# Keys loaded and projected first, filler products between score steps, the projection's bias moved to GpSimd, gates ahead of batch 1's projection

## The diff under test

The context and the key half of the weights are loaded first, the value half on its own later, and batch 0's keys are projected ahead of its normalized input's transposes. On VectorE the low part of these keys is taken between batch 0's deviation and its normalization. Batch 0's values are projected ahead of the scores, and batch 1's layer-1 values (`v11`) in the feed-forward part. In layer 0, `keep_busy(12)` follows eight score-only steps and `keep_busy(8)` two; in layer 1 three more steps get one. The projection's bias is no longer a product of one row by ones: GpSimd adds it to `xr`. The transposes of up's weight move between the last steps of layer 0's attention, and batch 0's first gates, ups and hidden rows go ahead of batch 1's projection. The declarations and some unchanged lines are left out.

```diff
         qb = sb("qb", [P, 2])
-        pb = sb("pb", [1, C])
-        one_row = sb("one_row", [1, P])
+        pb = sb("pb", [P, C])
         b1 = sb("b1", [P, C])
...
 
-            def tokens(name, xT, w, rows, col, bias=None):
+            def tokens(name, xT, w, rows, col):
 
...
                 for t in range(T):
-                    if bias is not None:
-                        nc.tensor.matmul(bank_of(name)[:, t * C:(t + 1) * C], one_row[:, :], bias[:, :],
-                                         start=True, stop=False)
                     for c in range(2):
...
                                                 xT[0:rows[c], c, t * P:(t + 1) * P], w[0:rows[c], c, col:col + C],
-                                                start=(c == 0 and bias is None), stop=(c == 1))
+                                                start=(c == 0), stop=(c == 1))
                 filled(last, name)
...
                 pe.wait_ge(sem("loaded_pj"), 16)
-                pe.wait_ge(sem("loaded_pb"), 16)
-                pe.wait_ge(sem("one_row_set"), 1)
                 wait_read(pe, f"OX{b}")
-                tokens(f"PJ{b}", yT[b], w_pj, (P, P), 0, pb)
+                tokens(f"PJ{b}", yT[b], w_pj, (P, P), 0)
 
...
             pe.wait_ge(sem("ident_ready"), 2)
-            keep_busy(64)
-            pe.wait_ge(sem("P_y0"), T)
-            transpose32("PX0", y[0])
+            keep_busy(32)
             pe.wait_ge(sem("ctx_ones"), B)
-            pe.wait_ge(sem("loaded_kv0"), 32)
+            pe.wait_ge(sem("loaded_k0"), 32)
             pe.wait_ge(sem("loaded_ctx0"), 16)
             features("k00", w_kv0, ctxT[0], (CK + 1, CK))
+            keep_busy(24)
+            pe.wait_ge(sem("P_y0"), T)
+            transpose32("PX0", y[0])
             pe.wait_ge(sem("loaded_q0"), 16)
...
             features("q01", w_q0, yT[1], (P, P))
-            for n in range(3):
-                attend(0, n)
+            pe.wait_ge(sem("loaded_v0"), 16)
             tokens("v00", ctxT[0], w_kv0, (CK + 1, CK), C)
-            attend(0, 3)
+            for n in range(4):
+                attend(0, n)
+                keep_busy(12)
             tokens("v01", ctxT[1], w_kv0, (CK + 1, CK), C)
-            for n in range(4, 9):
+            for n in range(4, 8):
                 attend(0, n)
+                keep_busy(12)
+            attend(0, 8)
             pe.wait_ge(sem("loaded_kv1"), 16)
...
                 attend(0, n)
-            tokens("v11", ctxT[1], w_kv1, (CK, CK), C)
+                if n < 11:
+                    keep_busy(8)
             for n, p, k in ((13, 0, 0), (14, 0, 1), (15, 1, 0), (16, 1, 1)):
...
             project(0)
-            for n in range(22, 26):
+            for n in range(22, 24):
                 attend(0, n)
+            weight_t(1, 0, 0)
+            weight_t(1, 0, 1)
+            attend(0, 24)
+            weight_t(1, 1, 0)
+            weight_t(1, 1, 1)
+            attend(0, 25)
             o_rows(0, 1)
-            weight(1)
             input_t(0, 0)
-            project_t(1)
-            project(1)
             gates_ups(0, 0)
+            project_t(1)
             input_t(1, 0)
+            project(1)
             weight(2)
             gates_ups(1, 0)
-            input_t(0, 1)
-            gates_ups(0, 1)
             hidden_t(0, 0)
             down(0, 0)
+            input_t(0, 1)
+            gates_ups(0, 1)
+            tokens("v11", ctxT[1], w_kv1, (CK, CK), C)
+            input_t(1, 1)
             hidden_t(1, 0)
             down(1, 0)
-            input_t(1, 1)
             gates_ups(1, 1)
...
             for n in range(7, 11 + LAG[1]):
+                if n < 10:
+                    keep_busy(8)
                 attend(1, n)
...
             whole = I // P * P
+            load("ctx0", ctxT[0][0:CK, :, :], ctx_t[0].rearrange("(c k) n -> k c n", k=CK))
             load("x0", xr[0][:, :, :], x[0].rearrange("(t p) c -> p t c", p=P))
-            load("q0", w_q0[:, :, :], q_w.rearrange("(c p) n -> p c n", p=P))
             load("x1", xr[1][:, :, :], x[1].rearrange("(t p) c -> p t c", p=P))
...
 
-            load("ctx0", ctxT[0][0:CK, :, :], ctx_t[0].rearrange("(c k) n -> k c n", k=CK))
-            load("kv0", w_kv0[0:CK, :, :], kv_w.rearrange("(c p) n -> p c n", p=CK))
-            load("kv0", w_kv0[CK:CK + 1, 0, :], kv_b.unsqueeze(0))
+            load("k0", w_kv0[0:CK, :, 0:C], kv_w[:, 0:C].rearrange("(c p) n -> p c n", p=CK))
+            load("k0", w_kv0[CK:CK + 1, 0, :], kv_b.unsqueeze(0))
+            load("q0", w_q0[:, :, :], q_w.rearrange("(c p) n -> p c n", p=P))
             load("ctx1", ctxT[1][0:CK, :, :], ctx_t[1].rearrange("(c k) n -> k c n", k=CK))
-            transposed("PX0", 0)
+            load("v0", w_kv0[0:CK, :, C:2 * C], kv_w[:, C:2 * C].rearrange("(c p) n -> p c n", p=CK))
             parts_hi("k", 0, 0)
+            transposed("PX0", 0)
             first_query()
...
             parts_hi("q", 0, 1)
+            values_in(0, 0)
             whole = I // P * P
...
             load("pj", w_pj[:, :, :], proj_w.rearrange("(c p) n -> p c n", p=P))
-            load("pb", pb[:, :], proj_b.unsqueeze(0))
+            load("pb", pb[:, :], proj_b.partition_broadcast(P))
             weight_step(0)
...
             load("down", nat["down"][:, :, 0:I], w_down.rearrange("(c p) n -> p c n", p=P))
-            values_in(0, 0)
             values_in(0, 1)
...
                 attend(0, n)
+            weight_step(1)
             values_in(1, 0)
             for n in range(9, 13):
-                if n == 11:
-                    weight_step(1)
                 attend(0, n)
-            values_in(1, 1)
             for n, p, k in ((13, 0, 0), (14, 0, 1), (15, 1, 0), (16, 1, 1)):
...
             transposed("OX0", 0)
-            for n in range(21, 26):
+            for n in range(21, 24):
                 attend(0, n)
-            weight(1)
+            weight_part(1, 0, 0)
+            weight_part(1, 0, 1)
             bring_table(ACT.Silu)
+            attend(0, 24)
+            weight_part(1, 1, 0)
+            weight_part(1, 1, 1)
+            attend(0, 25)
             quantized(0, 0)
-            transposed("OX1", 1)
             for c in range(2):
                 silu_of(0, c, 0)
+            transposed("OX1", 1)
             quantized(1, 0)
...
                 silu_of(1, c, 0)
+            hidden(0, 0)
             quantized(0, 1)
...
                 silu_of(0, c, 1)
-            hidden(0, 0)
-            hidden(1, 0)
+            values_in(1, 1)
             quantized(1, 1)
+            hidden(1, 0)
             for c in range(2):
...
 
+            def biased(b):
+
+                pool.wait_ge(sem("loaded_pb"), 16)
+                pool.wait_ge(sem(f"P_y{b}"), T)
+                for t in range(T):
+                    ins = nc.gpsimd.tensor_tensor(xr[b][:, t, :], xr[b][:, t, :], pb[:, :], ALU.add)
+                ins.then_inc(sem(f"xb_ready{b}"), 1)
+
             nc.gpsimd.memset(minus_half[:, :], -0.5).then_inc(sem("ident_zeroed"), 1)
...
                                         ).then_inc(sem("ident_ready"), 1)
+            nc.gpsimd.memset(stack["k"][0][:, :, :].bitcast(F32), MSC_PAIR).then_inc(sem("ones_set0"), 1)
             nc.gpsimd.memset(hq[:, :, I:IP], 0.0).then_inc(sem("hq_padded"), 1)
-            for b in batches:
-                nc.gpsimd.memset(stack["k"][b][:, :, :].bitcast(F32), MSC_PAIR).then_inc(sem(f"ones_set{b}"), 1)
+            nc.gpsimd.memset(stack["k"][1][:, :, :].bitcast(F32), MSC_PAIR).then_inc(sem("ones_set1"), 1)
             for l in (0, 1):
...
             weight_products(1)
+            for b in batches:
+                biased(b)
             weight_grid(2)
...
 
-            def normalize(s, src, b):
+            def normalize(s, src, b, meanwhile=lambda: None):
 
                 deviation(s, src, b)
+                meanwhile()
                 dve.wait_ge(sem(f"{s}_rstd{b}"), 1)
...
                 name = f"PJ{b}"
+                dve.wait_ge(sem(f"xb_ready{b}"), 1)
                 wait_filled(dve, name)
...
                 nc.vector.memset(nat[name][I % P:P, IC - 1, :], 0.0).then_inc(sem("pad_zeroed"), 1)
-            nc.vector.memset(one_row[:, :], 1.0).then_inc(sem("one_row_set"), 1)
             nc.vector.memset(step_bias[:, :], 23.0 * math.log(2.0) - STEP_EXP * STEP_AT[0]
                              ).then_inc(sem("step_bias_set"), 1)
-            for b in batches:
-                dve.wait_ge(sem(f"loaded_x{b}"), 16)
-                normalize("P", xr[b], b)
-            parts_lo("k", 0, 0)
+            dve.wait_ge(sem("loaded_x0"), 16)
+            normalize("P", xr[0], 0, lambda: parts_lo("k", 0, 0))
+            dve.wait_ge(sem("loaded_x1"), 16)
+            normalize("P", xr[1], 1)
             wait_filled(dve, "PX1")
...
             quantize_input(1, 0)
-            add_projection(1)
-            quantize_input(0, 1)
-            quantize_input(1, 1)
             for c in range(2):
...
```

(60 more changed lines are left out.)

## What the kernel has to compute

```python
def xattn(x, y, Wq, bq, Wkv, bkv):           # 16 heads of 16
    q, k, v = heads(x @ Wq + bq), heads(y @ Wkv_k + bkv_k), heads(y @ Wkv_v + bkv_v)
    return merge(softmax(q * 16 ** -0.5 @ k.T) @ v)

def fp4_linear(x, w):                        # both rounded in blocks of 16 to the FP4 grid
    return einsum('bsk,nk->bsn', fp4(x), fp4(w))

x = x + xattn(layernorm(x), ctx, q_w, q_b, kv_w, kv_b) @ proj_w + proj_b
h = layernorm(x)
x = x + fp4_linear(silu(fp4_linear(h, w_gate)) * fp4_linear(h, w_up), w_down)   # 256 -> 704 -> 256
x = x + xattn(layernorm(x), ctx, Wq, 0, Wkv, 0)       # masked rows of queries: equal weights
x = x + clip(round(layernorm(x) / s), -127, 127) * s @ (ternary - 1).T + bias
```

## Where the time went without the edit

| What | Value |
|---|---|
| Time, three runs | 197.7 us median (196.29 to 197.96) |
| The profiled execution | 198.17 us; span of its slowest core 196.4 us |
| PE busy | 150.2 us (76%) |
| DVE busy | 137.3 us (70%) |
| ACT busy | 76.3 us (39%) |
| POOL busy | 52.3 us (27%) |
| Chain that ended last | PE 43%, DVE 29%, ACT 9%, issue 8%, DMA 6% |

### Profiler output for the unedited kernel

The page is one execution under the profiler, slowest core; times in us unless marked ns, Lnnn a source line. Parts: engine busy times, 40 slices in busy tenths (PEclk is TensorE's granted clock), DMA queues, the critical chain, the costliest instruction groups (busy, mean ns, idle before and its releaser), DMA issues.

```text
span 196.4 us, 2997 instructions; the slowest of 8 cores (192.3 to 196.4 us)
## 1 busy us (share of the span) xinstructions
PE 150.2 (76%) x1020; PEld 95.3 (49%) x1020; DVE 137.3 (70%) x301; ACT 76.3 (39%) x146; POOL 52.3 (27%) x78
## 2 busy tenths in 40 slices
PE   6695299694998896779939987989699659887512
PEld 6584264351643454646626566568486323343301
DVE  2568559999439317833889887958938996867583
ACT  2033521249279844610231121141422056898301
POOL 8312485921996994000000000010001000001010
PEclk9999855555579998755888999999969975999985
DMA  4949997410000000000000000003131200000011
GB/s 120 245 135 129 215 206 172 125 11 5 0 5 0 5 0 3 0 0 0 0 0 0 2 0 3 0 1 105 45 90 30 54 1 7 2 5 3 0 53 53
DMA packets 13843, 8.98 MB, mean 46 GB/s; under 512 B 3714, under 2 KB 13187, under 8 KB 13828
## 3 DMA queue, kind: packets, MB, share of 16 engines
q1 hardware_dynamic: 10416, 5.45, 12.2%
q10 hardware_dynamic: 3412, 3.35, 8.3%
HBM read 5.05 MB, written 0.52 MB: 28 GB/s over the span
## 4 chain that ended last, share of the span: by engine, by line
PE 43%; DVE 29%; ACT 9%; issue 8%; DMA 6%; SPq 2%; POOL 1%; DVEq 0%; ACTq 0%
PE banks L269 13%; DVE negmax L1072 10%; PE banks L254 9%; PE banks L327 6%; ACT probs L744 5%; PE banks L308 3%; PE banks L263 3%; DMA xr<-in_x 3%; PE banks L291 2%; DMA k_stack<-k_parts 2%; PE banks L359 2%; PE banks L251 2%; PE banks L232 2%; DVE w_amax L1052 2%; SPq L583 2%
## 5 line engine op out<-in xcount | busy, mean ns | idle before, releaser
L1072 DVE TENSOR_REDUCE negmax<-banks 128x2 f32<-128x512 f32 x64 | 39.9, 684 | 13.5 <-PE banks L291 13.5
L744 ACT ACTIVATE probs<-banks 128x512 f32<-128x512 f32 x64 | 34.1, 599 | 17.1 <-PE banks L308 16.7
L269 PE MATMUL banks<-w_gu,f_qT 128*128 128x352 f32 x64 | 22.9, 518 | 0.9 <-ACT f_qT L654 0.9
L327 PE MATMUL banks<-probs,v_aug 128*32 128x256 f32 x256 | 19.0, 419 | 2.9 <-ACT probs L744 1.9
L291 PE MATMUL banks<-k_stack,q_stack 48*128 48x256 f16 x128 | 15.3, 335 | 6.5 <-issue 4.1
L308 PE MATMUL banks<-q_stack,k_stack 50*128 50x256 f16 x128 | 13.9, 309 | 7.3 <-DVE negmax L1072 5.5
L269 PEld LDWEIGHTS banks<-w_gu,f_qT 128*128 128x128 f32 x64 | 13.9, 221 | 9.0 <-issue 2.5
L254 PE MATMUL banks<-w_kv,ctxT 96*128 96x256 f32 (+1 forms) x32 | 15.1, 653 | 1.7 <-DVE q_parts L1032 1.7
L893 POOL TENSOR_TENSOR rstd_Q<-var_eps_Q,minus_half 128x1 f32<-128x1 f32 (+1 forms) x3 | 1.8, 596 | 52.7 <-DVE var_eps_Q L999 52.7
L269 PE MATMUL banks<-w_dn,w_quantized 128*128 128x256 f32 x48 | 12.9, 426 | 2.2 <-ACT w_quantized L654 1.6
L254 PEld LDWEIGHTS banks<-w_kv,ctxT 96*128 96x128 f32 (+1 forms) x32 | 10.1, 331 | 5.4 <-DVE q_parts L1032 2.0
(11 more groups left out here) (133 smaller groups left out, 263.0 us busy)
## 6 DMA issues: line engine op xcount, KB each, us to landing
k_stack<-k_parts SPq DMA_DIRECT2D x24, 64.0 KB, 2.7
q_stack<-q_parts SPq DMA_DIRECT2D x13, 64.0 KB, 4.7
nat_gate<-in_L_ffn_w_down ACTq DMA_DIRECT2D x1, 704.0 KB, 10.1
nat_gate<-in_L_ffn_w_gate SPq DMA_DIRECT2D x1, 640.0 KB, 9.0
nat_up<-in_L_ffn_w_up ACTq DMA_DIRECT2D x1, 640.0 KB, 6.4
xr<-in_x SPq DMA_DIRECT2D x2, 256.0 KB, 6.9
out<-y SPq DMA_DIRECT2D x4, 128.0 KB, 1.7
ctxT<-in_ctx ACTq DMA_DIRECT2D x2, 192.0 KB, 6.9
```

Source lines behind the costliest of these rows:

```text
L269: last = nc.tensor.matmul(dst, a(c), b(c), start=(c == chunks[0]), stop=(c == chunks[-1]))
L327: last = nc.tensor.matmul(bank(O_BANK)[j * HB:(j + 1) * HB, (g % 2) * N:(g % 2 + 1) * N], v_aug[l][b][:, c, h, :], probs[:, h % 8, c * N:( ...
L744: read(nc.scalar.activation(probs[:, h % 8, :], bank_of(name), ACT.Exp, scale=SCALE), name)
L1072: read(nc.vector.tensor_reduce(negmax[l][b][:, :, j, p], bank_of(name).rearrange("p (t k) -> p t k", t=T), AX_X, ALU.max, negate=True), name)
```

## On the chip

Run time went down by 3.4%.

The changed kernel takes 191.1 us (189.8 to 192.6, four runs) against 197.7 us: a ratio of 0.966, with a 95% interval of 0.956 to 0.976. The profiled execution took 192.28 us, and its slowest core 190.5 us; the cores span 184.2 to 190.5 us, where before they spanned 192.3 to 196.4. It went from 193.9 to 186.4 us in the profiled executions.

What follows compares the result with a forecast made beforehand. Bounds: data up to the first scores, VectorE in the score-only stretch, TensorE from 50 to 60 us, the second projection alone in feed-forward. Terms 2 + 3 - 2 + 2 + 1 + 3.3 + 2 = 11.3, taken as 10: 187.7 us, range 182 to 195.

Steps and rivals of the forecast that it cites:

- Gates ahead of batch 1's projection: Feed-forward part: gates give VectorE hidden work in its wait, and up's transposes leave the chain; 2 us together.
- The fillers and a higher clock: Layer 0's attention, 50 to 60 us: a higher TensorE clock gives an estimated 2 us.
- The feared loss: Padded score steps: clock stays at half, eight steps cost 17 us, beyond VectorE's slack; near 201 us; slower by over 1% 0.06.
- The bias off TensorE: Projections: bias products of 1.19 and 1.15 us leave the chain; batch 1 gains 2.3 us, batch 0 about 1.
- Batch 1's layer-1 values (v11) out of the attention: Moved to the feed-forward part: 3 us out of a stretch TensorE binds, about 2 us paid back later.
- Batch 0's values (v00) ahead of the scores: Start of layer 0: the product moves into the wait for the stacks; counted as 2 us.
- the keys first: Start: stack transfers begin about 3 us sooner, but queries wait behind the keys' low part on VectorE; counted as 1 us.

## Afterwards

### Why the prediction was right, and which of its terms were not

The forecast, 187.7 us with a range of 182 to 195, holds the 191.1 us, and the direction was right with most of the weight. The forecast gain was 10 us, the measured one is 6.5 us (197.7 to 191.1), and it came by another way than the sum said.

**Main cause.** The kernel is faster because the feed-forward part starts sooner, and part of that lead lasts to its end. On the median core its first gate product comes at 77.4 us and not at 88.3, its last gate or up product ends 6.3 us sooner, and that is about the whole gain of 6.5 us. Two edits do that, and each taken back alone takes most of it back. With ScalarE's rounding step of up's weight put two attention steps later, as it was, the kernel takes 197.0 us (5.4 to 5.9 us lost, by ratio or median). With batch 1's projection put back ahead of batch 0's first gates, ups and hidden rows, it takes 196.6 us (4.4 to 5.5 us lost, by its two shortest executions or by all four). They don't add up, since each counts on the other and on the rest: the gates order alone, in the kernel before, gave 195.1 us, 2.6 us of gain. The early step alone in the kernel before, and the two together there, were not run, nor were up's transposes by themselves.

**The weight chain on GpSimd was not in the prediction at all.** All three weights go through one queue on GpSimd, and the reciprocal deviation that batch 0's feed-forward input needs stands last in it. Before, GpSimd sat idle for 7.77 us until ScalarE had made the step for up's weight; with the change it waits 1.44 us on the slowest core. The chain ended 2.9 us sooner on the median core (71.3 against 74.2 us). It is then held by something else: GpSimd waits 2.70 us for VectorE's rounding step of down's weight, which stands behind layer 0's last row maxima. The 2.8 us of bias additions put into the same queue fall ahead of that wait and cost nothing; with the step late there is no such wait, they do cost, and the chain ends at 77.8 us. No term of the prediction has this edit (one call moved from ahead of step 11 to ahead of step 9). The row that shows the wait in the kernel before is one of GpSimd's timeline:

```profile
48.38 3.52 POOL L925 TENSOR_TENSOR wf<-wf,w_step 128x384 f32<-128x384 f32 x4 [7.77 <-ACT w_step L765]
...
75.11 0.70 POOL L893 TENSOR_TENSOR rstd_F<-var_eps_F,minus_half 128x2 f32<-128x2 f32 x1
```

**Gates ahead of batch 1's projection: right in kind, too small.** The prediction gave it 2 us together with up's transposes, for VectorE's hidden work in a wait. Taking it back costs 4.4 to 5.5 us. VectorE's wait for the second projection, the reason given, is 2.0 us with the projection first. The larger part is the clock: TensorE then waits up to 4.9 us for VectorE to free a bank, and on four cores the granted clock from 95 to 100 us is 0.50 (1.2 GHz) and 16 gate and up products take about 7.6 us. On two cores of the same execution the wait is 3.7 us, the clock stays at 1.00, the 16 take 4.9 us, and these cores span 185.7 and 185.2 us. The other six span 189.2 to 192.3, and one of them that started its first gates at the same time as one of the two (81.6 and 81.5 us) ended 3.5 us after it. The Trainium skill, "TensorE: Matmul & The Clock Gate", section "HAM oscillation — how this bites in real kernels", tells of this pattern, matmuls that start cold after a wait (there a wait for DMA). The trace agrees on those four cores, by those numbers. What made the clock fall on some cores and not on others stays open.

**The fillers and a higher clock, 2 us: wrong.** The clock from 50 to 60 us was 0.65 before and 0.66 after. Over the whole span it rose from about 0.83 to 0.90. The fillers' share of that bought about 1.6 us on the median core, if anything: without them the kernel takes 192.1 us (ratio 0.968 against 0.966, not to be told apart) at a clock of 0.83 to 0.86. In the score-only stretch VectorE is the full engine (9.69 of 10 us from 30 to 40 before, 9.14 after), so faster products only wait longer. The feared loss, fillers at half clock past VectorE's slack, did not come either: from 22 to 30 us the clock was full. Twelve took 0.84 us there and 1.46 at half clock, where the forecast had 1.0 and 2.1.

**The bias off TensorE, 3.3 us, the largest term: wrong.** With the bias a product on TensorE again, all else changed, the kernel takes 189.8 us, not more. The sum counted two rows on the chain of waits before, 1.19 and 1.15 us, as if nothing stood beside them. Without them batch 0's projection is added 2 us sooner, but the next step waits for GpSimd's weight chain all the same (`rstd_F` at 71.3 us, and at 71.9 with the bias products). For batch 1 the gates now run first and VectorE has their hidden rows to quantize, so the projection no longer ends the wait; in the profile of the change VectorE adds it without waiting.

**Batch 1's layer-1 values (v11) out of the attention, 3 us won and 2 paid back: about right.** Put back, the kernel takes 192.8 us, 1.7 more, and the first gate comes 2.2 us later on the median core. The intervals overlap, so the net 1 us is neither shown nor refuted.

**Batch 0's values (v00) ahead of the scores, 2 us, and the keys first, 1 us: not seen at the end of the stretch.** With the old order of loads and first products, v00 kept ahead, the kernel takes 191.0 us. Keys first makes the median core's first scores 1.1 us earlier but the slowest core's 1.1 us later (22.6 against 21.5), and the slowest core is the metric. From the first scores to the last maximum the median core takes 37.3 us, before and after. Two things that gave time back there can be read in the traces. Up's load is issued behind v00's copy on ScalarE, at 22.84 and not at 17.54 us on the slowest cores, and VectorE waits for it: 1.9 us on core 4. And small VectorE operations grew, now that they run while GpSimd is busy (before, it was idle beside them). The instructions that use `w_inv`, before and after (duration in ns, smallest, median and largest):

```profile
L1056 DVE TENSOR_SCALAR w_inv<-w_inv x3: 209/210/210, 18.3 to 46.2; 128x96 f32<-128x96 f32 x3
```

```profile
L1079 DVE TENSOR_SCALAR w_inv<-w_inv x3: 209/914/920, 21.2 to 48.8; 128x96 f32<-128x96 f32 x3
```

The same instruction takes 0.21 us or 0.91. Together `w_scale` and `w_inv` take 4.5 us in the stretch on the median core, from 2.3 us. The Trainium skill, "SBUF — State Buffer", section "Who interferes with whom", says that VectorE in a two-port mode, which an operation of this kind can enter, and GpSimd block each other for a whole instruction. That agrees with the trace: each GpSimd operation beside the long ones (`w_grid`) takes 0.91 us. How much of the stretch these two explain was not tried. v00's own share was not tried either.

### What to carry to other kernels

Look at every in-order queue for the item that the next stage waits for, even on an engine that is 27% busy: here a small operation at the end of GpSimd's queue held back the whole next stage, and one call moved on a third engine was worth as much as the visible reordering. When one wait in such a queue is cut, look for the next: the bias additions, put in ahead of it, cost nothing here. Two rows on the chain of waits are worth their length only if nothing else ends just behind them; ask for each what the consumer waits for next. And a higher mean clock is no gain where another engine is full, while one fall of the clock around a row of 16 large products cost 1.7 to 2.7 us of them. Compare the cores of one execution: those that kept the clock show what an order costs without its fall.

### What was not expected of the hardware

- The length of a wait did not decide whether the clock fell. In the changed kernel all eight cores waited 2.97 us at one place (2.96 to 2.98); seven then took 6.61 to 6.66 us for 16 products, with a clock of 0.66 to 0.69 in a stretch of 5 us, and the eighth took 4.97 at 1.00. With the bias product back on TensorE the wait was 2.74 us, and three cores took 6.66 us and five 4.97. That kernel's median core spanned 183.9 us against 186.4; that the rarer fall is the reason was not tested.
- Such a fall shows behind it. Cores 3 and 4 of the changed kernel start their first gates at 80.3 and 80.4 us. Core 3, the one without the fall, ends its last gate or up product at 121.6 us, and core 4 at 124.2.
- Where the keys' loads went first, the key projection started anywhere from 5.0 to 7.2 us by core within one execution, and the first scores from 18.5 to 22.6 us. With the order of before the first scores spread over 1.0 us only (1.4 us in the kernel before).
- A VectorE operation of 96 elements a partition took 0.91 us in place of 0.21 while GpSimd ran its weight operations, 0.91 us each.
